# DLRM tower: gathering three more features in the first and the last pair of tiles, and turning chunk 2 earlier

## The chip, the cores and the metric

The kernel runs on one core of one Trainium2 chip. The metric is the device time of one launch in microseconds (us). The kernel before took 443.28 us, the median of three runs (441.07 to 444.11). The profile below is of one further execution of the same program.

Engines are named as in the profile: PE is TensorE's matmul side and PEld its weight loads, DVE is VectorE, ACT is ScalarE, POOL is GpSimd, SP is SyncE; PEq, SPq and ACTq are the sequencers that issue.

## The reference: what is computed

For 2048 samples, 32 embedding tables are looked up (one row of 128 floats each), all pairs of the 32 rows are multiplied to 496 dot products, 16 dense features are appended, and three dense layers follow.

```python
e = jnp.stack([tbl_0[ids[:, 0]], ..., tbl_31[ids[:, 31]]], axis=1)   # 2048 x 32 x 128
z = einsum('bfd,bgd->bfg', e, e)[:, iu, ju]                          # pairs above the diagonal: 496
h = concatenate([z, dense_ctx], axis=1)                              # 512
h = maximum(h @ W_top1 + b_top1, 0)                                  # 512
h = maximum(h @ W_top2 + b_top2, 0)                                  # 256
y = h @ W_top3                                                       # 1
```

Most tables have 1000 rows; others have 1250, 12,500 or 125,000.

## The kernel before, in words

**Tiling.** 128 samples are a tile and two tiles (256 samples) a pair; there are 8 pairs. Pair 0 is written out, pairs 1 to 6 run in a loop, pair 7 ("last") is written out again. A stage of one pair overlaps with the next pair's: the dense layers of pair p run beside the look-ups of pair p+1.

**Two ways to look up.** 19 features are *gathered*: POOL issues one indirect DMA per tile and feature (38 a pair, line 288), which writes 128 rows into one of seven buffers `gathered`. Four features (three in the last) make a *chunk*, so a tile has chunks 0 to 4 and the second tile chunks 5 to 9. PE *turns* a chunk (transposes, line 320) and ACT moves the result to `rows_T` (line 545). The other 13 features have tables of 1000 rows that stay in SBUF, split into a high and a low half: ACT copies (line 625, `table_hi`), DVE subtracts (line 750, `table_lo`). They are *selected*: DVE compares a row of ids, broadcast over the partitions, with row numbers (line 714, `onehot`), PE multiplies the result with the table (line 339) and ACT moves it (line 555). Two features are a *unit*, the thirteenth is unit 6. A unit of two costs 16 compares and 32 matmuls, unit 6 half of that.

**What sets the order.** Each engine's stream is written by hand and waits on semaphores. SP loads tables, id rows and weights: six raw table buffers are reused as DVE's subtraction frees them (`table_ready`), three buffers of id rows as the compares free them (`onehot_ready`). SP's queue is in order, so a load behind such a wait stands too. POOL gathers as far ahead as the seven buffers allow (`chunk_turned`). DVE in pair 0 alternates compares and subtractions, unit by unit, then compares for pair 1 and turns the first products around (`turn_doubles`, line 726). ACT issues two loads of the gather ids at the very start (lines 619 and 620), 128 rows of 19 ids for the first tile and 1920 rows of 19 ids (76 bytes) for the other fifteen.

**Inside one pair** (`to_first_gram` on PE, line 410): chunk 0, unit 2, chunk 1, unit 3, chunks 2 and 3, the previous pair's products (`turn_pairs`, line 373), unit 4, chunk 4, unit 5, chunk 5, unit 6, layer 1 of the previous pair (line 398), the first tile's products (`gram_doubles`, line 359), chunks 6 and 7; then units 0 and 1 of the next pair around chunks 8 and 9, layer 2 (line 406) and the second tile's products (`gram_singles`, line 368). Chunks share two PSUM banks with the products and the layers; chunk 2 and `turn_pairs` both use bank 1, so `turn_pairs` waits until ACT has moved chunk 2.

Of the kernel before, what the change touches and what calls it, by code (L numbers as in the profile page):

```python
# [11 lines left out]
P = 128  # L12
# [21 lines left out]
RAW_SLOTS = 6  # L34

# [38 lines left out]
def dlrm_tower(nc, dense, ids, ids_selected, tables_selected, tables_gathered,  # L74
# [4 lines left out]
    last = n_pairs - 1  # L79
    h1_n, h2_n = w2.shape  # L80
# [3 lines left out]
    with ExitStack() as ctx:  # L84
# [19 lines left out]

        dense_sb = sb("dense_sb", [P, n_tiles, N_DENSE])
# [61 lines left out]
        chunk_in = [[sem(f"chunk_in{b}_{c}") for c in range(NC)] for b in range(2)]  # L167
        hi_ready = sem("hi_ready")
# [37 lines left out]
        def id_loads(u, i, o):  # L206

            per_pair = UNIT_SLOT.count(UNIT_SLOT[u])
            return at(i, o, 16 * per_pair, 16 * UNIT_SLOT[0:u + 1].count(UNIT_SLOT[u]))
# [7 lines left out]
        def _(sp):  # L217
# [49 lines left out]
            with sp.Fori(0, n_pairs - 2) as i:  # L267
                for u in (0, 1, 2, UNITS - 1, *range(3, UNITS - 1)):
                    load_id_rows(i, 2, u)
            sp.wait_ge(out_stored, n_pairs * 16)  # L270

        @block.gpsimd
        def _(pool):
            for p in range(n_pairs):
                for t in range(2):
                    if p == 0 and t == 0:
                        pool.wait_ge(first_ids_in, 16)
                    elif p == 0:
                        pool.wait_ge(tile_ids_in, 16)
                    for c, (first, n) in enumerate(CHUNKS):  # L280
                        earlier = 2 * NC * p + earlier_use(GATHER_SLOT, NC * t + c)
                        if earlier >= 0:

                            pool.wait_ge(chunk_turned, earlier + 1)
                        pool.nop(nofuse=True)
                        for g in range(first, first + n):
                            slot_id = tile_ids[:, 2 * p + t, g:g + 1]
                            nc.gpsimd.indirect_dma_start(  # L288
                                gathered[:, GATHER_SLOT[NC * t + c], g - first, :], None, tables_gathered[g],
# [3 lines left out]
        def _(pe):  # L293
# [29 lines left out]

            def select(i, o, u):
# [5 lines left out]
                elif not known_first(i, o):  # L330
                    pe.wait_ge(sel_moved, at(i, o - 1, UNITS, UNITS - u))
                for j, (v, h, e) in enumerate(ENTRIES):
# [11 lines left out]
                    last_op.then_inc(onehot_used, 1)  # L344

            def gram_waits(i, o, t):
                pe.wait_ge(chunk_moved, at(i, o, 2 * NC, NC * (t + 1)))
                pe.wait_ge(sel_moved, at(i, o, UNITS, UNITS))
# [61 lines left out]
            def to_first_gram(i, o):  # L410
# [4 lines left out]
                turn(i, o, 1)  # L415
                select(i, o, 3)
                turn(i, o, 2)
# [5 lines left out]
                select(i, o, 5)  # L423
                turn(i, o, 5)
                select(i, o, 6)
# [9 lines left out]
            for u in range(UNITS):  # L435
                pe.wait_ge(table_ready, min(2 * u + 2, N_SEL))
# [3 lines left out]
                for cc in ((), (0,), (1,), (2, 3), (4,), (5,), (6, 7))[u]:  # L440
                    turn(0, 0, cc)
            gram_waits(0, 0, 0)
            gram_doubles(0)
            select(0, 1, 0)
            turn(0, 0, 8)
            turn(0, 0, 9)
            select(0, 1, 1)
# [67 lines left out]
            to_first_gram(0, last)  # L515
# [23 lines left out]
        def _(act):  # L539
            def move_chunk(i, o, cc, bank=None):  # L540
# [6 lines left out]
                    work_ps[:, chunk_bank[cc] if bank is None else bank, 0:n, :].rearrange("p f s -> p s f"), ACT.Copy).then_inc(chunk_moved, 1)  # L547

# [43 lines left out]
            def to_first_gram(i, o):  # L592
# [3 lines left out]
                move_chunk(i, o, 1)  # L596
                move_unit(i, o, 3)
                move_chunk(i, o, 2)
# [4 lines left out]
                move_unit(i, o, 5)  # L603
                move_chunk(i, o, 5)
                move_unit(i, o, 6)
# [3 lines left out]
            def step_and_next(i, o):  # L609
                to_first_gram(i, o)  # L610
                for cc in range(6, 2 * NC):
# [9 lines left out]
                          ).then_inc(tile_ids_in, 16)  # L621

# [7 lines left out]
            for u in range(UNITS):  # L630
                for f in range(2 * u + 2, min(2 * u + 4, N_SEL)):
                    split_table(f)
                move_unit(0, 0, u)
                for cc in ((), (0,), (1,), (2, 3), (4,), (5,), (6, 7))[u]:
# [218 lines left out]
```

## Time and profile before

| | us |
|---|---|
| median of three runs | 443.28 |
| the profiled execution, its own time | 443.52 |
| its span in the trace | 441.7 |
| PE busy | 396.4 (90%) |
| DVE busy | 334.3 (76%) |
| POOL busy | 292.8 (66%) |
| ACT busy | 134.6 (30%) |

"Busy" leaves out register, branch, semaphore and DMA-issuing instructions. In the timeline, a row is a start, a length, engine, line, operation, output<-input and a count; in brackets stands how long the engine was idle before it and what ended that. The chain of waits follows the work that ended last back to what released it. The start (some 81 us until pair 1), the loop (some 49.5 us a pair in its later passes) and the last pair (some 58 us) have different limits and are read one by one.

### The profile page before, as it was taken

To read this page: it belongs to the slowest core of one execution; us is meant where nothing else is said; L and a number is where in the kernel's file an instruction comes from. 1 tells how busy PE (TensorE), PEld (TensorE's weight loads), DVE (VectorE), ACT (ScalarE), POOL (GpSimd) and SP (SyncE) were. 2 spreads that over 40 slices of the span, in tenths; PEclk is the share of its full clock that TensorE was granted. 3 is DMA by queue.
4 is the path that set the end of the run, shared out by engine and by line. 5 is a ranking of instruction groups with operands and counts; after the bars stand their busy time and mean duration, and the time that the engine had idled before them with its cause. 6 is when DMAs were issued, how large, how long until landed. Compare 5 with 4: busy or idle time off the path is not lost.

```text
span 441.7 us, 13969 instructions
## 1 busy us (share of the span) xinstructions
PE 396.4 (90%) x5680; PEld 373.7 (85%) x5680; DVE 334.3 (76%) x921; ACT 134.6 (30%) x226; POOL 292.8 (66%) x308
## 2 busy tenths in 40 slices
PE   0556798799979999999999999999999999999987
PEld 0556788798968989899999989899999989899877
DVE  3889999798655986699595977599595978594321
ACT  1343522233212332342223332332223322333232
POOL 5775877777764777577776777677776777677000
PEclk9999899999996999999999999999999999999999
DMA  6999975443351342324542432435323352431000
GB/s 133 242 235 225 192 222 114 77 103 88 82 98 31 96 91 76 89 74 99 89 77 65 103 89 77 88 77 101 85 76 68 104 91 75 87 76 55 7 3 2
DMA packets 32171, 42.65 MB, mean 97 GB/s; under 512 B 11065, under 2 KB 25145, under 8 KB 32146
## 3 DMA queue, kind: packets, MB, share of 16 engines
q1 hardware_dynamic: 20242, 22.20, 24.7%
q0 software_dynamic: 9728, 19.94, 16.8%
q10 hardware_dynamic: 2176, 0.16, 0.4%
q8 instruction: 17, 0.28, 0.2%
q14 instruction: 8, 0.07, 0.0%
HBM read 42.27 MB, written 0.01 MB: 96 GB/s over the span
## 4 chain that ended last, share of the span: by engine, by line
PE 77%; DVE 9%; DMA 7%; issue 3%; ACT 3%; SPq 0%; ACTq 0%; DVEq 0%
PE sel_ps L339 38%; PE work_ps L398 11%; PE gram_ps L359 6%; DVE onehot L714 6%; PE gram_ps L368 6%; PE work_ps L406 6%; DMA w_sb<-tables_selected 6%; PE work_ps L320 5%; PE work_ps L377 2%; ACT rows_T L545 2%; DMA id_rows<-ids_selected 1%; DVE pairs L726 1%; PE work_ps L486 1%; DVE table_lo L750 1%; ACT table_hi L625 0%
## 5 line engine op out<-in xcount | busy, mean ns | idle before, releaser
L288 POOL DMA_INDIRECT gathered<-table,tile_ids x304 | 292.6, 962 | 115.2 <-issue 86.4
L714 DVE TENSOR_SCALAR onehot<-id_rows,row_no 128x256 fp32r<-128x256 int32 x832 | 260.0, 387 | 44.0 <-PE sel_ps L339 34.2
L339 PE MATMUL sel_ps<-onehot,table_hi 125*128 125x256 f32 x832 | 211.5, 293 | 28.3 <-DVE table_lo L750 27.8
L339 PE MATMUL sel_ps<-onehot,table_lo 125*128 125x256 f32 x832 | 206.0, 286 | 0.0
L339 PEld LDWEIGHTS sel_ps<-onehot,table_hi 125*128 125x128 f32 x832 | 162.4, 195 | 30.5 <-DVE table_lo L750 29.2
L339 PEld LDWEIGHTS sel_ps<-onehot,table_lo 125*128 125x128 f32 x832 | 162.6, 195 | 0.0
L555 ACT ACTIVATE rows_T<-sel_ps 128x512 f32<-128x512 f32 (+1 forms) x56 | 35.3, 631 | 120.8 <-PE sel_ps L339 94.6
L726 DVE STREAM_TRANSPOSE pairs<-gram_ps 32x1024 f32<-32x1024 f32 x32 | 39.9, 1246 | 41.3 <-PE gram_ps L359 40.9
L545 ACT ACTIVATE rows_T<-work_ps 128x512 f32<-128x512 f32 (+1 forms) x80 | 51.3, 682 | 53.8 <-PE work_ps L320 53.8
L398 PE MATMUL work_ps<-x,w_sb 128*128 128x256 f32 x224 | 49.5, 379 | 0.0
L398 PEld LDWEIGHTS work_ps<-x,w_sb 128*128 128x128 f32 x224 | 42.0, 190 | 5.5
L320 PE MATMUL work_ps<-ident,gathered 128*128 128x128 f32 x304 | 43.8, 277 | 1.2 <-issue 0.9
L320 PEld LDWEIGHTS work_ps<-ident,gathered 128*128 128x128 f32 x304 | 34.5, 142 | 3.0 <-issue 2.1
L368 PE MATMUL gram_ps<-rows_T 128*32 128x32 f32 x2048 | 26.5, 200 | 7.0 <-issue 5.0
L359 PEld LDWEIGHTS gram_ps<-rows_T 128*64 128x64 f32 x1024 | 30.5, 138 | 2.5 <-issue 2.5
L368 PEld LDWEIGHTS gram_ps<-rows_T 128*32 128x32 f32 x2048 | 22.4, 109 | 11.6 <-issue 10.7
L359 PE MATMUL gram_ps<-rows_T 128*64 128x64 f32 x1024 | 31.6, 223 | 0.0
L406 PE MATMUL work_ps<-x,w_sb 128*128 128x256 f32 x112 | 25.4, 380 | 0.4 <-ACT rows_T L545 0.4
L406 PEld LDWEIGHTS work_ps<-x,w_sb 128*128 128x128 f32 x112 | 20.7, 190 | 3.2 <-ACT rows_T L545 0.6
L573 ACT ACTIVATE x<-work_ps,vectors 128x256 f32<-128x256 f32 x28 | 11.8, 471 | 38.1 <-PE work_ps L398 38.1
L562 ACT ACTIVATE x<-work_ps 128x512 f32<-128x512 f32 x15 | 17.2, 1144 | 6.6 <-PE work_ps L377 6.6
L581 ACT ACTIVATE x<-work_ps,vectors 128x256 f32<-128x256 f32 x14 | 5.9, 471 | 42.3 <-PE work_ps L406 42.3
(42 smaller groups left out, 106.3 us busy)
## 6 DMA issues: line engine op xcount, KB each, us to landing
id_rows<-ids_selected SPq DMA_DIRECT2D x48, 256.0 KB
gathered<-table,tile_ids POOLq DMA_INDIRECT x304, 2.5
w_sb<-tables_selected SPq DMA_DIRECT2D x6, 448.0 KB
x<-tables_selected SPq DMA_DIRECT2D x4, 448.0 KB
pairs<-tables_selected SPq DMA_DIRECT2D x3, 448.0 KB
id_rows<-ids_selected SPq DMA_DIRECT2D x8, 128.0 KB
w_sb<-w SPq DMA_DIRECT2D x1, 1024.0 KB
w_sb<-w SPq DMA_DIRECT2D x1, 512.0 KB
```

The source lines that it names most:

```text
L288: nc.gpsimd.indirect_dma_start(gathered[:, GATHER_SLOT[NC * t + c], g - first, :], None, tables_gathered[g], bass.IndirectOffsetOnAxis(ap= ...
L320: last_op = nc.tensor.transpose(work_ps[:, chunk_bank[cc] if bank is None else bank, g, :], gathered[:, GATHER_SLOT[cc], g, :], ident[:, :])
L339: last_op = nc.tensor.matmul(sel_ps[:, u % 2, e, :], part[0:SEL_P, 2 * u + e, k, :], onehot[0:SEL_P, ONEHOT_SLOT[j], kk, :], start=(e == 0 ...
L359: last_op = nc.tensor.matmul(gram_ps[64 * j:64 * j + 64, 64 * s:64 * s + 64], rows, rows, start=True, stop=True)
L368: last_op = nc.tensor.matmul(singles()[32 * j:32 * j + 32, s, :], rows, rows, start=True, stop=True)
L398: last_op = nc.tensor.matmul(layer_ps(m, n), w1_sb[:, k, first:first + P], x0[:, k, :], start=(k == 0), stop=(k == K1 - 1))
L406: last_op = nc.tensor.matmul(layer_ps(0, n), w2_sb[:, k, n * P:(n + 1) * P], x1[:, k, :], start=(k == 0), stop=(k == K2 - 1))
L545: nc.scalar.activation(rows_T[:, t, :, N_SEL + first:N_SEL + first + n], work_ps[:, chunk_bank[cc] if bank is None else bank, 0:n, :].rear ...
L555: nc.scalar.activation(rows_T[:, :, :, 2 * u:2 * u + n].rearrange("p t s e -> p (t s) e"), sel_ps[:, u % 2, 0:n, :].rearrange("p e s -> p ...
L562: nc.scalar.activation(x0[:, :, t * P:(t + 1) * P].rearrange("p k (s q) -> p k q s", q=4), work_ps[:, bank, :, :].rearrange("p k (q s) -> ...
L714: last_op = nc.vector.tensor_scalar(onehot[:, ONEHOT_SLOT[j], kk, :], unit_ids(u, e), row_no[:, k:k + 1], None, ALU.is_equal)
L726: last_op = nc.vector.transpose(pairs[quadrant, :, :], doubles()[quadrant, :, q % 2, :].rearrange("p s g -> p g s"))
```

## The change

In the first and the last pair only ten features (units 0 to 4) are selected; features 10 to 12 are gathered there instead, three more indirect DMAs per tile out of `tables_selected`, so 12 in all. For these, ACT issues four small loads of ids, one for each of the four tiles concerned (128 partitions of 3 ids, each element by itself, since the ids of one feature lie together), behind the two loads it already had. DVE adds the table's offset to them, in three instructions that become the first of its stream, and `extra_rows_ready` lets POOL gather. The extra chunks go to buffers 6 and 1, PE turns them (`turn_extra`) and ACT moves them (`move_extra`). All 13 tables are still loaded and split, as pairs 1 to 6 select from them; ACT's split of table 12 now stands behind the two extra moves. In all pairs but the first, chunk 2 is turned and moved ahead of unit 3 instead of behind it. In pair 0 it is now alone behind unit 3, and chunk 3 goes with chunk 4 behind unit 4.

```diff
+FLEX = 10
+N_EXTRA = N_SEL - FLEX
+FLEX_UNITS = FLEX // 2
+EXTRA_SLOT = [6, 1]
...
 @block.sync
             load_table(3)
-            load_id_rows(0, 0, UNITS - 1)
             for u in range(2, UNITS - 1):
 
                 load_table(2 * u)
-                load_id_rows(0, 0, u)
+                if u < FLEX_UNITS:
+                    load_id_rows(0, 0, u)
                 load_table(2 * u + 1)
...
 @block.gpsimd
+            def gather_extra(p, t):
+                edge = 2 * (p > 0) + t
+                if t == 0:
+                    pool.wait_ge(extra_rows_ready, 1)
+                    if p > 0:
+                        pool.wait_ge(chunk_turned, 2 * NC * (p - 1) + 9)
+                else:
+                    pool.wait_ge(chunk_turned, 2 * NC * p + 2)
...
+                    if p in (0, last) and t == 1:
+                        gather_extra(p, 0)
+                        gather_extra(p, 1)
...
 @block.tensor
-            def to_first_gram(i, o):
+            def to_first_gram(i, o, edge=False):
                 turn(i, o, 0)
                 select(i, o, 2)
                 turn(i, o, 1)
+                turn(i, o, 2)
                 select(i, o, 3)
-                turn(i, o, 2)
                 turn(i, o, 3)
                 pe.wait_ge(chunk_moved, at(i, o, 2 * NC, 3))
                 turn_pairs(i, o - 1, 1, 1)
                 select(i, o, 4)
                 turn(i, o, 4)
-                select(i, o, 5)
-                turn(i, o, 5)
-                select(i, o, 6)
+                if edge:
+                    pe.wait_ge(x0_ready, at(i, o - 1, 2, 2))
+                    turn_extra(last, 0, 1)
+                    pe.wait_ge(chunk_moved, at(i, o, 2 * NC, 5))
+                    turn_extra(last, 1, 0)
+                    pe.wait_ge(sel_moved, at(i, o, UNITS, FLEX_UNITS + 2))
+                    turn(i, o, 5)
+                else:
+                    select(i, o, 5)
+                    turn(i, o, 5)
+                    select(i, o, 6)
...
 @block.scalar
+            for j, tile in enumerate(EDGE_TILES):
+                act.dma_start(extra_ids[:, j, :], ids_selected[FLEX:N_SEL, tile * P:(tile + 1) * P].rearrange(
+                    "f p -> p f"), allow_slow_non_contiguous=True).then_inc(extra_ids_in, 16)
...
+            move_extra(0, 0, 1)
+            move_extra(0, 1, 0)
+            split_table(N_SEL - 1)
...
 @block.vector
+            dve.wait_ge(extra_ids_in, 64)
+            for f in range(N_EXTRA):
+
+                last_op = nc.vector.tensor_scalar(extra_rows[:, :, f], extra_ids[:, :, f], (FLEX + f) * SEL_ROWS, None,
+                                                  ALU.add)
+            last_op.then_inc(extra_rows_ready, 1)
             dve.wait_ge(row_no_in, 16)
             compare(0, 0, 0)
...
-            for u in range(2, UNITS):
+            for u in range(2, FLEX_UNITS):
                 compare(0, 0, u, (0,))
                 split_table(2 * u)
-                if 2 * u + 1 < N_SEL:
-                    split_table(2 * u + 1)
+                split_table(2 * u + 1)
                 compare(0, 0, u, (1,))
+            for f in range(FLEX, N_SEL):
+                split_table(f)
```

Three places show what moved. The first is the start of DVE's stream (of the kernel before, then of the changed one; `x`, `pairs` and `w_sb` are raw table buffers there).

```order
L699 UNCONDITIONAL_BRANCH [waits barrier_Pool_Activation_PE_DVE_SP_release]
L714 TENSOR_SCALAR onehot<-id_rows,row_no 128x256 [waits id_row_in0,row_no_in]
L714 TENSOR_SCALAR onehot<-id_rows,row_no 128x256 x15
L750 TENSOR_TENSOR table_lo<-pairs,table_hi 125x1024 [waits hi_ready]
L750 TENSOR_TENSOR table_lo<-x,table_hi 125x1024 [waits hi_ready]
```

```order
L787 UNCONDITIONAL_BRANCH [waits barrier_Pool_Activation_PE_DVE_SP_release]
L873 TENSOR_SCALAR extra_rows<-extra_ids 128x4 [waits extra_ids_in]
L873 TENSOR_SCALAR extra_rows<-extra_ids 128x4 x2
L802 TENSOR_SCALAR onehot<-id_rows,row_no 128x256 [waits id_row_in0,row_no_in]
L802 TENSOR_SCALAR onehot<-id_rows,row_no 128x256 x15
```

The three additions stand ahead of everything else on DVE, behind a wait for all four small loads.

The second is SP's stream around the load of the fifth table, in the changed kernel. Ahead of these rows stand the loads of the first id rows and of tables 0 to 3.

```order
L250 DMA w_sb<-tables_selected 112x1024
L251 DMA w_sb<-tables_selected 13x1024
L243 DMA id_rows<-ids_selected 128x2x256 [waits onehot_ready]
L250 DMA w_sb<-tables_selected 112x1024
L251 DMA w_sb<-tables_selected 13x1024
L250 DMA pairs<-tables_selected 112x1024 [waits table_ready]
```

The wait on `onehot_ready` (DVE's first 16 compares) stands behind table 4 as before; what went is the load of unit 6's id rows ahead of table 4.

The third is ACT's stream at the end of pair 0's look-ups, in the changed kernel.

```order
L710 ACTIVATE table_hi<-w_sb 125x1024 [waits table_in11]
L632 ACTIVATE rows_T<-sel_ps 128x256x2 [waits onehot_used]
L616 ACTIVATE rows_T<-work_ps 128x128x4 [waits chunk_turned]
L616 ACTIVATE rows_T<-work_ps 128x128x3 [waits chunk_turned]
L622 ACTIVATE rows_T<-work_ps 128x128x3 [waits extra_turned] x2
L710 ACTIVATE table_hi<-pairs 125x1024 [waits table_in12]
```

Table 12's copy (the last row) now comes behind unit 4's move, chunks 3 and 4 and the two extra chunks; DVE's subtraction for table 12 waits for it, and behind that stand 24 compares for pair 1.

## Rows read from the trace of the kernel before

**Rows 1.** The chain of waits over the whole span, shares by engine.
```profile
PE 77%; DVE 9%; DMA 7%; issue 3%; ACT 3%; SPq 0%; ACTq 0%; DVEq 0%
```

**Rows 2.** Timeline of DVE in pair 0: start, length, operation, count, [idle before].
```profile
7.46 4.99 DVE L714 TENSOR_SCALAR onehot<-id_rows,row_no 128x256 fp32r<-128x256 int32 x16 [7.46 <-DMA id_rows<-ids_selected]
...
50.68 2.40 DVE L750 TENSOR_TENSOR table_lo<-w_sb,table_hi 125x1024 fp32r<-125x1024 f32 x2
53.01 3.77 DVE L714 TENSOR_SCALAR onehot<-id_rows,row_no 128x256 fp32r<-128x256 int32 x12
...
66.72 2.49 DVE L726 STREAM_TRANSPOSE pairs<-gram_ps 32x1024 f32<-32x1024 f32 x2
```

**Rows 3.** Who waited for whom, whole run: total us, times, longest.
```profile
DVE onehot L714 <- DMA id_rows<-ids_selected: 9.4, 2, 7.5
...
DVE table_lo L750 <- ACT table_hi L625: 2.6, 4, 1.1
```

**Rows 4.** DMA queues of the page: ACT's queue; packets, MB, share of 16 engines.
```profile
q10 hardware_dynamic: 2176, 0.16, 0.4%
```

**Rows 5.** View of `tile_ids`: its two loads and the gathers, issue to landing.
```profile
DMA to landing us min/median/max: 1.8/2.5/12.6
```

**Rows 6.** Timeline of ACT and its queue in pair 0.
```profile
1.21 0.47 ACTq L620 DMA_DIRECT2D tile_ids<-ids  x1
...
24.63 1.06 ACT L625 ACTIVATE table_hi<-w_sb 125x1024 fp32r<-125x1024 f32 x1 [1.66 <-DMA w_sb<-tables_selected]
...
57.27 0.63 ACT L555 ACTIVATE rows_T<-sel_ps 128x512 f32<-128x512 f32 x1 [3.85 <-PE sel_ps L339]
57.79 0.73 ACT L545 ACTIVATE rows_T<-work_ps 128x512 f32<-128x512 f32 x1
```

**Rows 7.** Timeline of SP's queue: the load of unit 2's id rows, behind table 4's.
```profile
12.47 0.39 SPq L227 DMA_DIRECT2D id_rows<-ids_selected  x1
```

**Rows 8.** Windows: us, busy PE, PEld, DVE, ACT, POOL, clock, DMA share, GB/s.
```profile
6.00:24.00 18.00, 5.72 (x32) 5.52 (x32) 14.41 (x36) 4.72 (x5) 14.22 (x13) 1.00 1.08 237
```

**Rows 9.** Timeline of POOL: the last pair's gathers of chunk 5 (first) to 9 (last).
```profile
384.75 0.94 POOL L288 DMA_INDIRECT gathered<-table,tile_ids  x1 [2.00 <-PE work_ps L320]
...
407.30 0.95 POOL L288 DMA_INDIRECT gathered<-table,tile_ids  x1 [0.30 <-issue]
```

**Rows 10.** Timeline of PE: chunk 1's turn, the turn behind unit 5; `turn_pairs` in the loop.
```profile
35.16 0.60 PE L320 MATMUL work_ps<-ident,gathered 128*128 128x128 f32 x4
...
57.07 0.60 PE L320 MATMUL work_ps<-ident,gathered 128*128 128x128 f32 x4
...
294.75 0.65 PE L377 MATMUL work_ps<-ident,pairs 128*128 128x128 f32 x4 [0.52 <-ACT rows_T L545]
```

**Rows 11.** Chain of waits, a later pass of the loop: start, length, what.
```profile
284.58 0.65 PE work_ps L320 x4
...
299.56 3.84 PE sel_ps L339 x32
...
303.84 2.01 PE sel_ps L339 x16
```

**Rows 12.** Timeline of DVE in the same pass.
```profile
286.23 1.36 DVE L714 TENSOR_SCALAR onehot<-id_rows,row_no 128x256 fp32r<-128x256 int32 x4 [4.59 <-PE sel_ps L339]
...
292.04 20.06 DVE L714 TENSOR_SCALAR onehot<-id_rows,row_no 128x256 fp32r<-128x256 int32 x64
```

**Rows 13.** Chain of waits: pair 1's unit 2, then the last pair.
```profile
82.08 4.10 PE sel_ps L339 x32
...
383.37 0.60 PE work_ps L320 x4
...
398.40 3.84 PE sel_ps L339 x32
...
404.59 6.91 PE work_ps L398 x32
...
423.34 1.30 PE gram_ps L368 x82
```

More of the change, by code:

```diff
@@ L167, in dlrm_tower @@
         chunk_in = [[sem(f"chunk_in{b}_{c}") for c in range(NC)] for b in range(2)]
+        extra_ids_in = sem("extra_ids_in")
+        extra_rows_ready = sem("extra_rows_ready")
+        extra_in = [sem(f"extra_in{t}") for t in range(2)]
+        extra_turned = sem("extra_turned")
         hi_ready = sem("hi_ready")
@@ L208, in id_loads @@
             per_pair = UNIT_SLOT.count(UNIT_SLOT[u])
-            return at(i, o, 16 * per_pair, 16 * UNIT_SLOT[0:u + 1].count(UNIT_SLOT[u]))
+            n = UNIT_SLOT[0:u + 1].count(UNIT_SLOT[u])
+            if not known_first(i, o):
+                n -= UNIT_SLOT[FLEX_UNITS:].count(UNIT_SLOT[u])
+            return at(i, o, 16 * per_pair, 16 * n)
         def unit_end(u):
@@ L269, in _ @@
                     load_id_rows(i, 2, u)
+            for u in range(FLEX_UNITS, UNITS):
+                sp.wait_ge(id_row_in[UNIT_SLOT[u]], id_loads(u, 0, last))
             sp.wait_ge(out_stored, n_pairs * 16)
@@ L322, in turn, with turn_extra @@
                 last_op.then_inc(chunk_turned, 1)
+            def turn_extra(p, t, bank):
+                pe.wait_ge(extra_in[t], 16 * N_EXTRA * (1 + (p > 0)))
+                for g in range(N_EXTRA):
+                    last_op = nc.tensor.transpose(work_ps[:, bank, g, :], gathered[:, EXTRA_SLOT[t], g, :],
+                                                  ident[:, :])
+                last_op.then_inc(extra_turned, 1)
             def select(i, o, u):
@@ L433, in to_first_gram @@
                 turn(i, o, 7)
-            for u in range(UNITS):
-                pe.wait_ge(table_ready, min(2 * u + 2, N_SEL))
+            for u in range(FLEX_UNITS):
+                pe.wait_ge(table_ready, 2 * u + 2)
                 select(0, 0, u)
@@ L602, in to_first_gram @@
                 move_chunk(i, o, 4)
-                move_unit(i, o, 5)
-                move_chunk(i, o, 5)
-                move_unit(i, o, 6)
+                if edge:
+                    move_extra(last, 0, 1)
+                    move_extra(last, 1, 0)
+                    move_chunk(i, o, 5)
+                else:
+                    move_unit(i, o, 5)
+                    move_chunk(i, o, 5)
+                    move_unit(i, o, 6)
                 move_x1(i, o - 1, 0)
@@ L760, in to_first_gram @@
                 compare(i, o, 4)
-                compare(i, o, 5)
-                compare(i, o, 6)
+                if not edge:
+                    compare(i, o, 5)
+                    compare(i, o, 6)
             def gram0_and_next(i, o):
```

70 lines of the change are left out of this document (51 added, 19 removed).

## The prediction

> **What bounds the kernel now.** I read the chain of waits first, for what the end hangs on; then the timelines of DVE, ACT, SP and POOL in pair 0, since the change works mostly there; then one later pass of the loop on PE and DVE; then the last pair. The reader is to see three stages with different limits.
>
> Over the span the chain is PE's for 77% [rows 1]. The start is not: there DVE sets the pace. Its first compares begin at 7.46, when their id rows land, and it comes to the first products at 66.72 without having waited for them [rows 2]. Its waits in between are few: 2.6 us in four for ACT's copies of tables, and 9.4 − 7.5 = 1.9 us for later id rows [rows 3], together 4.5 us. So whatever delays DVE's first instruction by more than 4.5 us arrives at 66.72 and is carried to pair 1, whose unit 2 starts at 82.08 [rows 13].
>
> A pass of the loop takes 49.4 us (284.58 to 383.37 are two) [rows 11, 13]. Most of it is PE's, but one stretch is DVE's: from 286.23, when PE frees a buffer of compares, DVE works without a gap; its 64 compares from 292.04 take 20.06 us, 0.313 us each, so the 40 of units 4 to 6 are done at 304.6 [rows 12]. PE's unit 6 starts at 303.84 and takes 2.01 us for 16 matmuls, where 32 took 3.84 [rows 11]: it already waits 0.1 us for those compares. POOL needs 1.25 us a gather (384.75 to 407.30 are 18 steps) [rows 9], 47.6 us for the 38 of a pair, a little less than the pass.
>
> **The change part by part.** The sum goes against the profiled execution's own 443.5 us (its span is 441.7); that is 0.2 us over the median 443.28.
>
> *The ids for the extra gathers.* DVE's first instruction now waits for four loads of 384 single ids, 1536 elements, issued on ACT's queue behind the load of 1920 short rows. That load was issued at 1.21 [rows 6] and took the longest time to landing, 12.6 us [rows 5]: 13.8. The new ones come behind it. No row shows such a load, so I bound it. Below: as quick as the smallest load, 1.8 us [rows 5], hence 15.6. By count: 12.6 × 1536 / 1920 = 10.1 us more, 23.9. Above: the packets of ACT's queue need next to no time themselves, 0.4% of 441.7 = 1.8 us of the 16 engines for 2176 packets [rows 4]; what took 12.6 us was waiting for turns beside SP's table loads, which with the gathers keep the DMA engines full (237 GB/s, share 1.08, from 6 to 24 us) [rows 8]. That load ends by itself: behind table 4 SP waits for DVE's first 16 compares, which let it go on at 12.47 before [rows 7] and now come after the ids. Table 4 was ready for ACT at 24.63 [rows 6]; then SP's queue is empty and the ids have the engines almost to themselves, so they land by 24.6 + 2.5 (the median time to landing, [rows 5]) = 27.1. I take **25.0**, between the count and the end of the table loads.
>
> The three additions are put at 0.4 us (their 4 columns cost less than a compare of 256 at 0.31, up to 0.9 together). So the first compares start at 25.4 instead of 7.46, 18.0 later; the 4.5 us of waits go, as every table up to the fifth has landed by then: **+13.5**.
>
> The Trainium skill would have it otherwise: "DMA: Bandwidth & Descriptors", section "Queues, rings and completion order", says that a DMA engine takes turns between queues by whole packets, typically 9 to 17 descriptors from one queue before the next. By that rule, an estimate, the 96 ids of an engine need 6 to 11 turns, some 3 us beside table rows, and land near 17; the sum would be 8 us lower. The trace speaks against it: 120 rows an engine would by that rule have needed at most 14 turns, and they took 12.6 us [rows 5]. It is the first rival below.
>
> *Units 5 and 6 of pair 0.* 24 compares less on DVE at 0.313: **−7.5**. PE's 48 matmuls less lie beside DVE's work and count nothing; nor do the id rows no longer loaded.
>
> *Table 12 on ACT.* Its copy stands behind unit 4's move and the extra chunks. Count from DVE's last compare of unit 4. For unit 5, that compare ended at 55.5 (8 of the 12 from 53.01) [rows 2], PE was on to the turn at 57.07 [rows 10], ACT moved the unit at 57.27 [rows 6]: 1.7 us after. Then 0.5 to the next start and 0.7 for chunk 3 [rows 6], some 0.5 for each of the three chunks of three features with 0.2 for PE's turn between them, and 1.06 for the copy: ready at 5.4 to 5.6. DVE has only two subtractions to do until then, 2.40 us [rows 2]. It waits 3.0 us with 24 compares for pair 1 behind it: **+3.0**.
>
> *POOL.* Pair 0 gathers six features more, 7.5 us, and the second extra chunk waits for chunk 1's turn, which is late with DVE. Chunk 1 is turned 13.5 us later than at 35.8 [rows 10], at 49.3 to 49.6; from there 3 + 19 gathers of 1.25 us and 1 to 2 us for gathers that take longer put the first gather of pair 1 at 78.5. PE can turn chunk 3 of pair 1 when its last gather has landed, 15 × 1.25 + 2.5 = 21.3 us later, and wants it 9.0 us into the pair. So the pair cannot usefully start before 90.8; by DVE it starts at 81 + 13.5 − 7.5 + 3.0 = 90. These are close: **+0.5**. After that POOL needs 47.6 us a pair against 49.4 and gets ahead again.
>
> *Chunk 2 earlier.* It takes away PE's 0.52 us wait for ACT's move [rows 10], 0.6 with the restart. But unit 6 cannot end sooner than DVE's compares allow, which hang on unit 2 [rows 11, 12]. In the later passes it is worth 0 to 0.1; in pair 1 the gathers take it; pair 2 may keep it: **−0.6** for the loop.
>
> *The last pair.* From unit 5 at 398.40 to layer 1 at 404.59 are 6.2 us [rows 13]. In their place come two extra turns, with ACT's moves of unit 4, chunk 4 and both extra chunks between them: 2.4 us until chunk 5 is turned and layer 1 starts. That is −3.8, and chunk 2 gives 0.6. Are the gathers in time? The second extra chunk waits for chunk 1's turn, 5 us into the pair; chunks 5 to 9 then start at 393.0 instead of 384.75, 8.2 later, so the last one starts at 415.5 and lands at 418, 34.6 us into the pair that began at 383.37 [rows 9, 13]. Without waiting, the products behind it would start at 423.34 − 383.37 − 4.6 = 35.4; with turn and move it is 35.6: **−4.4**.
>
> **Sum:** 13.5 − 7.5 + 3.0 + 0.5 − 0.6 − 4.4 = +4.5, 448.0 us: slower by 1.1% than the median. About 1% is what a measurement of this kernel can tell from no change, so 438.8 to 447.7 counts as the same.
>
> **The rivals.**
>
> *The ids come early.* The place is DVE's first wait. Each us earlier is a us gained down to 11.9; from 20.5 on the whole change turns to a gain. At 17, as by the page's rule, 440.0 us. For it: the ids are 6 KB in all. Against it: 12.6 us for 146 KB of short rows while the tables load [rows 5, 8]. The time would then lie inside 1%, or just below at 15.6 (438.6).
>
> *The ids cost nothing,* landing before 11.9 beside the long load: 448.0 − 13.1 = 434.9, faster by 1.9%. It needs them to overtake the load ahead of them on the same queue, for which no row speaks.
>
> *Smaller waits behind them.* ACT's copy of table 12 comes in time after all and chunk 2 pays in every pass (six times 0.6): 448.0 − 3.0 − 3.0 = 442. For it: the semaphore waits are estimates. Against it: ACT runs in order, and unit 6 already waits.
>
> *Gathers bind.* POOL has 12 gathers more, 15 us, and no slack in pair 0. If what I put at 1 to 2 us for longer gathers comes to 4, beside tables that now load later, pair 1 starts 2 to 3 us later: 450.5.
>
> **How the numbers follow.** The forecast, ids between 23.5 and 27, holds 446.5 to 450 and gets 0.54. Early ids 0.16, no cost 0.05, smaller waits 0.12, gathers 0.13. The range leaves out the case without cost, the early edge of early ids and the upper edge of the gathers: 439.0 to 451.0, its likeliest part being 446.5 to 450. Faster by over 1%: 0.05 and 0.05 of early ids, 0.10. Slower by over 1%: 0.34 of the forecast's 0.54 and 0.12 of the gathers, 0.46. Within 1%: 0.44.
>
> **What the profile of the changed kernel would show.** DVE's first row near 25 with an idle time that a DMA of `extra_ids` ended; 17 or less there makes the forecast wrong by the difference. SP's queue empty until DVE's first compares end near 30. One wait of 3 us on DVE for table 12's copy. PE's unit 2 of pair 1 near 91. In the loop, passes as long as before, with `turn_pairs` no longer waiting and unit 6 waiting longer. In the last pair layer 1 starts some 16.6 us after its first turn instead of 21.2. Passes shorter by 0.5 us, or a start without the long first wait, would prove the argument wrong.

## The result and the profile after

The changed kernel takes **455.77 us** (median of four runs, 454.73 to 456.74), the kernel before 443.3: a ratio of 1.029, with a 95% interval of 1.024 to 1.034. The prediction was 448.0, in a range that ended at 451.0. It had the sign right and missed the size. Ratios here and below go by each kernel's fast executions alone, and of e8 and e10 the one that was profiled was a slow one.

The span of the profiled execution is 453.2 us, 11.5 more than before. Cut at three places that both timelines have, the two kernels compare so:

| stretch (us) | before | after | difference | predicted |
|---|---|---|---|---|
| start, to the first matmul of pair 1's unit 2 | 82.08 | 92.58 | +10.5 | +9.5 |
| loop, from there to the last pair's unit 2 | 301.82 | 302.74 | +0.9 | −0.6 |
| last pair, from there to its `gram_singles` | 39.44 | 35.33 | −4.1 | −4.4 |
| tail, from there to the end | 18.36 | 22.55 | +4.2 | 0 |

The chain's shares by engine answer to [rows 1]; DMA and POOL have taken part of what was DVE's (9% before):

```profile
PE 76%; DMA 6%; issue 5%; POOL 5%; DVE 5%; ACTq 1%; ACT 1%; POOLq 0%
```

**The start.** The timeline of DVE and SP's queue in pair 0 (start, length, engine, line, operation, output<-input, count, [idle before]):

```profile
25.07 0.31 DVE L873 TENSOR_SCALAR extra_rows<-extra_ids 128x4 int32<-128x4 int32 x3 [25.07 <-DMA extra_ids<-ids_selected]
25.28 4.98 DVE L802 TENSOR_SCALAR onehot<-id_rows,row_no 128x256 fp32r<-128x256 int32 x16
...
65.90 1.22 DVE L841 TENSOR_TENSOR table_lo<-pairs,table_hi 125x1024 fp32r<-125x1024 f32 x1 [4.03 <-ACT table_hi L710]
67.04 7.51 DVE L802 TENSOR_SCALAR onehot<-id_rows,row_no 128x256 fp32r<-128x256 int32 x24
74.48 2.49 DVE L817 STREAM_TRANSPOSE pairs<-gram_ps 32x1024 f32<-32x1024 f32 x2
```

```profile
11.05 0.76 SPq L251 DMA_DIRECT2D w_sb<-tables_selected  x1
30.29 0.39 SPq L243 DMA_DIRECT2D id_rows<-ids_selected  x1
```

The first DVE row answers to the first of [rows 2]: the ids land at 25.07, and DVE has waited from the beginning. The bracket of 65.90 is the wait for table 12. `turn_doubles` begins at 74.48 instead of 66.72, 7.8 later. SP issues nothing between 11.8 and 30.29, since the load at 30.29 waits for DVE's first compares (12.47 before, [rows 7]). The DMA engines run dry for that. The window from 25 to 30 us has 52 GB/s at a share of 0.19 (last two columns); in the kernel before the same window has 232 GB/s at 1.05:

```profile
25.00:30.00 5.00, 0.00 (x0) 0.00 (x0) 4.93 (x19) 0.00 (x0) 3.78 (x5) 1.00 0.19 52
```

So the other tables come later, beside gathers that come later too. POOL's timeline and then the chain of waits (start, length, what) show what sets the end of the start:

```profile
48.75 1.92 POOL L305 DMA_INDIRECT gathered<-tables_selected,extra_rows  x1 [17.87 <-PE work_ps L365]
...
79.48 0.94 POOL L333 DMA_INDIRECT gathered<-table,tile_ids  x1 [0.30 <-issue]
```

```profile
74.49 5.39 DMA gathered<-table,tile_ids
...
79.92 0.66 PE work_ps L365 x4
80.58 3.83 PE sel_ps L393 x32
...
88.77 1.97 issue
```

POOL stands 17.87 us for chunk 1's turn before the second extra chunk. Chunk 8's last gather takes 5.39 us to land where 2.5 is the median [rows 5], and PE's turn of it at 79.92 is on the chain, not DVE's work. By DVE alone pair 1 would be 7.8 late. The gathers make `turn_pairs` 10.0 late (85.33, 75.33 before), and `gram_singles` behind it, with PE's stop at 88.77, adds 0.5; the kernel before stops there as well, for 1.70 us (see e4). So pair 1 is 10.5 late, as PE's timeline has it ([rows 13]: 82.08):

```profile
92.58 0.57 PE L393 MATMUL sel_ps<-onehot,table_hi 125*128 125x256 f32 x1
```

**The tail.** The chain behind the last gather:

```profile
426.89 2.58 DMA gathered<-table,tile_ids
429.52 0.56 PE work_ps L365 x3
430.65 1.30 PE gram_ps L423 x82
431.94 1.42 PE work_ps L557 x11
433.37 0.88 issue
434.25 0.72 PE work_ps L557 x5
434.96 1.18 PE gram_ps L423 x79
436.14 1.84 issue
438.24 3.53 PE gram_ps L557 x16
```

Before, this code ran without a stop from 423.34 on [rows 13]. Now PE stops twice with nothing that the chain can name ("issue"): for 0.88 us after 11 of the 16 matmuls of a half of layer 1, and for 1.84 within `gram_singles`, after 123 of its 128 matmuls (the chain counts the 79 that lie on it). Behind the second stop 16 matmuls take 3.53 us; the 16 at line 557 at 444.09 take 1.79. The window shows why, in its third last column, the granted clock:

```profile
438.00:442.00 4.00, 4.00 (x24) 3.96 (x24) 1.87 (x3) 0.19 (x1) 0.00 (x0) 0.57 0.02 4
```

0.57 is a mixture of the two levels, 1.2 and 2.4 GHz, mostly the lower one, right after PE stood. The two stops are 2.7 us together. What is behind them, until layer 2 starts, takes some 1.4 us more than in the kernel before, where this stretch also waits for DVE. Together that is the 4.2.

### The profile page after: what moved, and what is told of

Its sections match the earlier page's. It is cut to its first block, busy times and chain, and to the rows that moved or that the text cites. A ratio compares the mean times of both kernels' runs of the same rounds, so it can differ in the third digit from the quotient of the medians.

```text
span 453.2 us, 13777 instructions
## 1 busy us (share of the span) xinstructions
PE 391.8 (86%) x5596; PEld 366.6 (81%) x5596; DVE 317.8 (70%) x876; ACT 134.2 (30%) x226; POOL 302.3 (67%) x320
## 3 DMA queue, kind: packets, MB, share of 16 engines
q1 hardware_dynamic: 19826, 21.81, 23.2%
## 4 chain that ended last, share of the span: by engine, by line
PE 76%; DMA 6%; issue 5%; POOL 5%; DVE 5%; ACTq 1%; ACT 1%; POOLq 0%
PE sel_ps L393 39%; PE work_ps L453 9%; PE work_ps L365 7%; PE gram_ps L423 6%; POOL gathered L333 5%; PE gram_ps L414 5%; PE work_ps L461 5%; DMA extra_ids<-ids_selected 4%; DVE onehot L802 3%; DMA gathered<-table,tile_ids 2%; DVE table_lo L841 2%; PE work_ps L432 1%; ACTq L705 1%; PE gram_ps L557 1%; PE work_ps L557 1%
## 5 line engine op out<-in xcount | busy, mean ns | idle before, releaser
L333 POOL DMA_INDIRECT gathered<-table,tile_ids x304 | 289.7, 953 | 101.5 <-issue 88.5
L802 DVE TENSOR_SCALAR onehot<-id_rows,row_no 128x256 fp32r<-128x256 int32 x784 | 243.6, 386 | 38.7 <-PE sel_ps L393 38.3
L393 PE MATMUL sel_ps<-onehot,table_hi 125*128 125x256 f32 x784 | 201.3, 295 | 38.9 <-DVE table_lo L841 38.3
L393 PE MATMUL sel_ps<-onehot,table_lo 125*128 125x256 f32 x784 | 194.3, 286 | 0.0
L393 PEld LDWEIGHTS sel_ps<-onehot,table_hi 125*128 125x128 f32 x784 | 152.6, 195 | 43.2 <-DVE table_lo L841 39.0
L393 PEld LDWEIGHTS sel_ps<-onehot,table_lo 125*128 125x128 f32 x784 | 152.7, 195 | 0.0
L632 ACT ACTIVATE rows_T<-sel_ps 128x512 f32<-128x512 f32 (+1 forms) x52 | 32.7, 632 | 132.1 <-PE sel_ps L393 104.1
L365 PE MATMUL work_ps<-ident,gathered 128*128 128x128 f32 x304 | 45.0, 279 | 7.8 <-DMA gathered<-table,tile_ids 5.0
L365 PEld LDWEIGHTS work_ps<-ident,gathered 128*128 128x128 f32 x304 | 34.6, 143 | 10.5 <-DMA gathered<-table,tile_ids 5.7
L423 PE MATMUL gram_ps<-rows_T 128*32 128x32 f32 x2048 | 27.9, 200 | 8.8 <-issue 6.6
L423 PEld LDWEIGHTS gram_ps<-rows_T 128*32 128x32 f32 x2048 | 23.2, 109 | 14.0 <-issue 13.4
L305 POOL DMA_INDIRECT gathered<-tables_selected,extra_rows x12 | 12.4, 1030 | 23.8 <-PE work_ps L365 20.7
L650 ACT ACTIVATE x<-work_ps,vectors 128x256 f32<-128x256 f32 x28 | 11.8, 471 | 38.0 <-PE work_ps L453 38.0
## 6 DMA issues: line engine op xcount, KB each, us to landing
w_sb<-tables_selected SPq DMA_DIRECT2D x6, 448.0 KB
x<-tables_selected SPq DMA_DIRECT2D x4, 448.0 KB
pairs<-tables_selected SPq DMA_DIRECT2D x3, 448.0 KB
```

The source lines that it names most:

```text
L305: nc.gpsimd.indirect_dma_start(gathered[:, EXTRA_SLOT[t], f, :], None, tables_selected.rearrange("f p (k d) -> (f p k) d", d=P), bass.Indi ...
L333: nc.gpsimd.indirect_dma_start(gathered[:, GATHER_SLOT[cc], g - first, :], None, tables_gathered[g], bass.IndirectOffsetOnAxis(ap=slot_id, ...
L365: last_op = nc.tensor.transpose(work_ps[:, chunk_bank[cc] if bank is None else bank, g, :], gathered[:, GATHER_SLOT[cc], g, :], ident[:, :])
L393: last_op = nc.tensor.matmul(sel_ps[:, u % 2, e, :], part[0:SEL_P, 2 * u + e, k, :], onehot[0:SEL_P, ONEHOT_SLOT[j], kk, :], start=(e == 0 ...
L423: last_op = nc.tensor.matmul(singles()[32 * j:32 * j + 32, s, :], rows, rows, start=True, stop=True)
L632: nc.scalar.activation(rows_T[:, :, :, 2 * u:2 * u + n].rearrange("p t s e -> p (t s) e"), sel_ps[:, u % 2, 0:n, :].rearrange("p e s -> p ...
```

## The experiments

The last columns are the median of all runs and the ratio to the kernel before (95% interval), which was run again beside each experiment (medians 442.1 to 442.7). The places are those of the table above, from one profiled execution each.

| kernel | unit 2 of pair 1 | unit 2, last pair | tail | time, us | ratio |
|---|---|---|---|---|---|
| before | 82.08 | 383.90 | 18.4 | 443.3 | 1 |
| after | 92.58 | 395.32 | 22.6 | 455.8 | 1.029 (1.024 to 1.034) |
| e1 turn of chunk 2 alone | 81.25 | 383.20 | 18.5 | 442.7 | 0.999 (0.995 to 1.002) |
| e2 first pair alone | 96.16 | 402.56 | 18.7 | 461.1 | 1.041 (1.035 to 1.047) |
| e3 last pair alone | 82.80 | 385.90 | 18.5 | 442.1 | 0.997 (0.993 to 1.001) |
| e4 after, PE's code shifted | 93.05 | 398.16 | 18.4 | 454.1 | 1.026 (1.019 to 1.032) |
| e5 after, no wait for ids | 80.26 | 385.14 | 20.9 | 446.0 | 1.010 (1.002 to 1.018) |
| e6 after, ids first | 90.28 | 397.26 | 21.1 | 453.5 | 1.024 (1.020 to 1.029) |
| e7 after, table 12 earlier | 93.25 | 396.33 | 21.5 | 454.4 | 1.027 (1.020 to 1.034) |
| e8 after, other buffers | 94.80 | 401.41 | 21.0 | 456.6 | 1.024 (1.015 to 1.034) |
| e9 all remedies | 81.06 | 383.94 | 18.4 | 440.3 | 0.994 (0.990 to 0.997) |
| e10 after, weights late | 102.22 | 404.35 | 23.2 | 458.4 | 1.034 (1.027 to 1.042) |
| e11 e9 with half the shift, weights late | 81.34 | 381.88 | 18.8 | 441.8 | 0.998 (0.995 to 1.001) |

### e1: the turn of chunk 2 alone

```diff
 (in the kernel before, PE; ACT's moves likewise)
                 turn(i, o, 1)
+                turn(i, o, 2)
                 select(i, o, 3)
-                turn(i, o, 2)
```

> The kernel before with chunk 2 turned and moved ahead of unit 3, and nothing else. Theory: the loop's passes hang on DVE's compares for units 4 to 6, so PE only waits later for the same thing; loop 301.9 us +-0.6 from pair 1's unit 2 to the last pair's, time 443 (442.4 to 443.9). Rival (the turn of the pairs really gains 0.6 in each pass): 439.5 to 440.5.

442.68 us, a ratio of 0.999, and 301.95 us for the loop. The wait of `turn_pairs` for ACT [rows 10] is gone and the loop is no shorter (301.82 before): the first pass is 0.4 us longer, the second 0.3 shorter, the other four agree within 0.1. PE waits later for the compares [rows 11, 12]. In a later pass of the changed kernel it is unit 5 that shows this, as twice 8 matmuls take 1.22 us each, the pace of DVE's four compares, where the 16 ahead of them took 2.00:

```profile
210.73 2.00 PE sel_ps L393 x16
...
212.76 1.22 PE sel_ps L393 x8
...
214.02 1.22 PE sel_ps L393 x8
```

### e2 and e3: one edge alone

```diff
 (e2: the changed kernel, last pair as before)
-            to_first_gram(0, last, True)
+            to_first_gram(0, last)
-                    if p in (0, last) and t == 1:
+                    if p == 0 and t == 1:
 (e3: the changed kernel, first pair as before; DVE's additions behind pair 0's work)
-                    if p in (0, last) and t == 1:
+                    if p == last and t == 1:
```

> The changed kernel with the last pair as before (19 gathered, 13 selected); the first pair and the turn of chunk 2 stay. Theory: start +10.8, loop +0.6, last pair 0 to -0.6, tail from the singles to the end near the old 18.4 us unless PE's code lies badly again: 454 to 455, so that the last pair's part of the change brought no gain at all net of its tail. Rival (first pair's cost is less and the tail carries it): 449 to 451.

> The changed kernel with the first pair as before; only the last pair gathers 22, and DVE adds the offsets to the ids behind pair 0's work. Theory (the tail's 4.2 us of stops and halved clock come from where PE's code lies, not from the work): singles start 4 us earlier than before and the tail is between 18.4 and 20 us, 439 to 441. Rival (the tail's loss belongs to a last pair that waits for gathers): tail 22.5, 443.3 to 444.

e3: the last pair's singles begin at 421.18, 35.3 us after unit 2 (39.4 before), and the tail is 18.5. So the last pair's gain of 4.1 us is real, and the 4.2 us in the changed kernel's tail did not belong to it. In time little is left, 442.1 instead of 439 to 441, and an interval that holds 1. The profiled execution lost 0.7 at the start and 1.3 in the loop, 1.2 of it in the first pass, where PE's stop in pair 1's `gram_singles` is 4.48 us long (3.32 before; such stops are the matter of e4).

e2 missed: 461.1 instead of 454 to 455. Its tail is 18.7, but its start is 3.6 us longer than the changed kernel's and its first pass 4.0 longer, though PE's and POOL's instructions are the same up to the loop. POOL's timeline shows a difference where the second extra chunk is issued:

```profile
49.58 5.45 POOL L305 DMA_INDIRECT gathered<-tables_selected,extra_rows  x1 [18.58 <-PE work_ps L365]
55.33 2.66 POOL L305 DMA_INDIRECT gathered<-tables_selected,extra_rows  x1 [0.30 <-issue]
```

A gather that takes POOL 0.94 us elsewhere took 5.45 and 2.66, beside table loads (230 GB/s, share 1.08, from 50 to 60 us). From there the gathers carry the lateness: the chain has two that land after 6.83 us (issued at 69.56) and 5.22 us (103.36). Unit 0 of pair 1 between them takes 5.95 us for its 32 matmuls, where 3.84 is usual, as part of it runs at the lower clock. Why the changed kernel itself got through the same place with one gather of 1.92 stays open.

### e4: shifting PE's code

```diff
+            pe.wait_ge(row_no_in, 16)
+            for _ in range(84):
+                nc.tensor.matmul(gram_ps[0:32, 0:SEL_K], row_no[:, 0:1].to_broadcast([P, 32]), row_no[:, :], start=True, stop=True)
             for u in range(FLEX_UNITS):
                 pe.wait_ge(table_ready, 2 * u + 2)
```

> The changed kernel with 84 tiny matmuls (result unused) at the very start of PE's program, where PE stands idle until 30 us: they shift PE's later code by 84 weight loads and 84 matmuls, as many as the last pair's code stood later in the kernel before (48 + 48 - 12). Theory (PE's instruction fetch, a matter of where the code lies): the stops of 0.88 and 1.84 us between 431 and 438 go, the 16 matmuls behind them take 1.8 to 2.0 us, tail 18.4 to 18.9, time 451 to 452.2. Rival (the stops and the halved clock belong to the work of the last pair): tail 22.5, time 455.5 to 456.

The padding came out twice as long as meant, 168 matmuls and as many weight loads, in time that PE has nothing to do. PE's timeline at the start, then the chain at the end:

```profile
2.45 9.13 PE L500 MATMUL gram_ps<-row_no 128*32 128x8 f32 x168 [2.45 <-DMA row_no<-row_numbers]
```

```profile
433.44 1.30 PE gram_ps L423 x82
434.74 1.98 PE work_ps L560 x16
436.72 1.39 PE gram_ps L423 x100
438.13 1.26 DVE pairs L828
```

Both stops and the lower clock are gone, with the last pair's work unchanged: tail 18.4. The theory holds for the tail. The time missed (454.1, not 451 to 452.2), since the shift made a new stop of 2.40 us in pair 0's `gram_doubles` at 67.71, and the gathers behind it gave 2.8 us more until the last pair.

The other kernels bear it out. In e5 to e8 PE's instructions lie where the changed kernel has them, and all four stop after just 11 of those 16 matmuls and 123 of those 128 singles, with quite different starts. In e5:

```profile
421.77 1.42 PE work_ps L552 x11
423.20 0.81 issue
424.00 0.72 PE work_ps L552 x5
424.72 1.18 PE gram_ps L418 x79
425.89 1.56 issue
```

e10, which adds waits to PE's code, stops one matmul earlier at both places, after 10 (1.38 us) and 122 (2.00); e2, e3, e4, e9 and e11, whose code lies elsewhere, stop at neither place, and for 0.4 us at most within these singles. The page of the changed kernel has a queue for instructions, 16 packets with 0.26 MB in all, so 16 KB each:

```profile
q8 instruction: 16, 0.26, 0.2%
```

The trace has these packets by time, and that settles what PE stops for. Two of them took from 431.65 to 432.69 and from 435.74 to 436.68, and PE went on at 434.25 and 437.98, 1.56 and 1.30 us after their ends. It is the same everywhere: in the 13 traces of the table PE stops 42 times for 0.6 us or more with "issue" as the only reason, and each time it goes on 1.2 to 1.6 us after the end of such a packet. Between the two stops of the tail lie just 128 weight loads and 128 matmuls, 256 instructions. So PE stops for its instructions, at places that recur by count and not by what the code does.

The kernel before has two such stops, too, in the `gram_singles` of pair 0 (1.70 us) and of pair 1 (3.32 us, in the loop's first pass; at the same instruction of the five later passes there is none). The changed kernel has both after the same number of matmuls, 597 and 1337, though other work stands ahead of them; the kernels with padding stop in pair 0 after 725, which is 128 more. The stop in pair 0, of the kernel before and of the changed one:

```profile
79.68 1.32 PE L368 MATMUL gram_ps<-rows_T 128*32 128x32 f32 x101 [1.70 <-issue]
```

```profile
90.73 1.06 PE L423 MATMUL gram_ps<-rows_T 128*32 128x32 f32 x59 [1.97 <-issue]
```

The Trainium skill, "Runtime: NRT & Kernel Launch", section "Instruction fetch mechanics", says that instructions come in blocks of 16 KiB while the engine executes, and that the cost of crossing a block is mostly hidden. The size agrees with the queue's row. Mostly hidden agrees as well, as 12 of the changed kernel's 16 packets came without such a stop; the other four cost 7.4 us, where 128 loads and 128 matmuls of `gram_singles` pass in 1.30 us and one packet takes 0.9 to 1.3.

### e5 and e6: the wait for the ids

```diff
 (e5: ids as three more columns, three tables given by themselves)
-        "ids": ids[:, gathered],
+        "ids": ids[:, gathered + selected[FLEX:]],
-            dve.wait_ge(extra_ids_in, 64)
 (e6: the four small loads moved)
             act.dma_start(tile_ids[:, 0, :], ids[0:P, :]).then_inc(first_ids_in, 16)
+            for j, tile in enumerate(EDGE_TILES):
+                act.dma_start(extra_ids[:, j, :], ...)
             act.dma_start(tile_ids[:, 1:, :], ...)
```

> The changed kernel with the three extra ids as columns 20 to 22 of the gather ids (the two loads it already had), and tables 10 to 12 given a second time by themselves, so that no small loads, no additions and no wait at the head of DVE are left. Theory (the wait for the ids costs the start its 10 to 13 us): DVE's first compares at 7.5, chunk 1's turn and with it the second extra gather near 36 instead of 48.75, unit 2 of pair 1 at 80 to 83 instead of 92.8, tail as bad as before (22.5, PE's code lies where it lay): 443 to 446. Rival (the start hangs on POOL's twelve more gathers whatever DVE does): 450 or more.

> The changed kernel with the four small loads of ids ahead of the load of 1920 rows on ACT's queue instead of behind it. Theory (each DMA engine serves this queue one piece at a time between SP's table rows, in the order of issue): the ids land at 12 to 17 us instead of 25, tile_ids behind them at 20 to 27, early enough for POOL's second tile at 27.4; DVE's first compares at 12 to 17, unit 2 of pair 1 at 82 to 87, 445 to 450. Rival (single elements land only when the table loads have run out, whatever stands ahead of them): ids at 24 to 26, 455 to 456.

e5: DVE's first compares at 7.54, the second extra chunk issued at 35.86 after a wait of 3.30, unit 2 of pair 1 at 80.26. That is 12.3 us earlier than in the changed kernel and 1.8 earlier than before, so the wait for the ids is what the start lost. The time, 446.0, is at the upper end of the forecast, as the tail is still 20.9 and the first pass 1.2 longer than before, with a stop of PE of 4.28 us in it (3.32 before).

e6: the ids land at 15.54, within the theory's 12 to 17. The view of `extra_ids` in e3, where DVE does not wait and SP goes on loading tables, is the counterpart; there the same loads behind the long one took up to 24.4 us:

```profile
DMA to landing us min/median/max: 16.1/18.7/24.4
```

So the order on the queue and the table loads beside it decide when they land, as the prediction had it. But of 9.5 us only 2.3 reached pair 1, and the time is 453.5 instead of 445 to 450. POOL now issues the second extra chunk 8.4 us earlier, into the table loads:

```profile
40.33 5.43 POOL L305 DMA_INDIRECT gathered<-tables_selected,extra_rows  x1 [9.06 <-PE work_ps L365]
46.07 4.07 POOL L305 DMA_INDIRECT gathered<-tables_selected,extra_rows  x1 [0.30 <-issue]
```

and the chain waits 10.21 us for its third gather (50.44), which is to be turned ahead of pair 0's products.

### e7, e8 and e10: the other steps of the start

```diff
 (e7: ACT copies table 12 ahead of unit 4's move)
-                for f in range(2 * u + 2, 2 * u + 4):
+                for f in range(2 * u + 2, 2 * u + 4 + (u == FLEX_UNITS - 1)):
 (e8: buffers in pair 0)
+FIRST_SLOT = [0, 1, 2, 3, 4, 0, 1, 2, 3, 4]
+def extra_slot(p, t):
+    return (5, 6)[t] if p == 0 else (6, 1)[t]
 (e10: SP)
+            for u in (2, UNITS - 1, 3):
+                load_id_rows(0, 1, u)
             sp.wait_ge(table_ready, N_SEL)
+            sp.wait_ge(chunk_turned, 9)
```

> The changed kernel with ACT's copy of table 12 ahead of unit 4's move instead of behind the extra moves. Theory as it stands after the comparison (at the start the gathers and their landing set the end, DVE is 3 us ahead of them): DVE's 4.0 us wait goes, the time stays, 454.5 to 456. Rival (the step of the prediction, +3.0 on the path): 451.5 to 453.

> The changed kernel with other buffers in pair 0: the extra chunks go to 5 and 6, which are free, chunk 6 to 1, 8 to 3 (so POOL no longer stands still for chunk 1's turn before the second extra chunk, but before chunk 5 for chunk 0's turn and before chunk 6 for chunk 1's). The ids' wait and the copy of table 12 stay. Theory (gathers bind the start by 3 us over DVE): POOL's first gather of pair 1 at 72 to 75 instead of 79.5, unit 2 of pair 1 at 89.5 to 91 instead of 92.8, time 452.5 to 454. Rival (DVE binds, gathers lie beside it): 455 to 456.

> The changed kernel with the loads of the dense layers' weights behind chunk 8's turn (before: issued at 67 us, while pair 0's last gathers run), id rows of units 2, 6 and 3 ahead of them, and the wait for the weights at layer 1 instead of ahead of the loop. Theory (at the start the gathers' landing beside the weights sets the end, 5.4 us instead of 2.5): chunk 8's last gather lands in 2.5 to 3.5 us, unit 2 of pair 1 at 89.5 to 91 instead of 92.6, where DVE is next; time 452.5 to 454. Rival (the landing is long because POOL's queue is, or another engine binds the start): 455 to 456.

e7 is a test of +3.0: the wait for ACT is gone, and DVE reaches `turn_doubles` only 0.9 us earlier, because it now stands 3.75 us at the next place, the first compares for pair 1: their id rows, which SP issued at 58.92, land at 66.02. In the changed kernel they land at 66.55, half a us before DVE asks for them. Pair 1 starts no earlier. Its chain shows what took the gain: tables done earlier let SP issue the weights at 62.38 instead of 67.15, and a gather issued at 64.84 landed 10.05 us later.

```profile
66.11 7.53 DVE L801 TENSOR_SCALAR onehot<-id_rows,row_no 128x256 fp32r<-128x256 int32 x24 [3.75 <-issue]
```

```profile
64.84 10.05 DMA gathered<-table,tile_ids
```

e8 misses on its mechanism in the execution that was profiled, its longest (459.5 us). POOL gathers the second extra chunk at 31.12, as meant, but its next two gathers hold it for 9.85 and 7.04 us, and pair 1's first gather comes at 84.14, not at 72 to 75:

```profile
44.76 9.85 POOL L330 DMA_INDIRECT gathered<-table,tile_ids  x1 [10.10 <-PE work_ps L362]
54.91 7.04 POOL L330 DMA_INDIRECT gathered<-table,tile_ids  x1 [0.30 <-issue]
```

Its two shortest executions, 452.2 and 454.1, have no trace and lie about where the theory put them, so e8 decides nothing; the ratio cannot tell it from the changed kernel. e10 brought nothing, 455.0 at best instead of 452.5 to 454; in its profiled execution, the longest (464.7), the second extra chunk was held for 5.44 and 4.07 us and landed 9.95 us after its last issue. Moving one load away from the gathers does not help where others fill the engines; that the weights alone were at fault is not borne out.

### e9 and e11: all remedies together

e9 is e5, e7, e8 and e4's padding in one; e11 has half the padding and e10's order of loads besides.

> All of these together: ids with the gather ids, the other buffers in pair 0, ACT's copy of table 12 earlier, and the 84 tiny matmuls at PE's start that shift its later code. Theory: DVE begins the first products 7 to 8 us earlier than in the kernel before, then the gathers bind (44 of 1.25 us for pair 0 and 16 for chunk 3 of pair 1, landing near 85): unit 2 of pair 1 at 76 to 78.5 (82.1 before); last pair 4 us shorter, tail 18.4 to 18.9: 433.5 to 437, faster than both. Rival (selecting less and gathering more only moves the bound to POOL): 440 to 443.

> The kernel with all the remedies again, but half the tiny matmuls at PE's start (42 instead of 84: with 84 PE stood still for 3.03 us in the first products of pair 0), and the weights behind chunk 8's turn. Theory: no stop in pair 0's first products and gathers that land in 2.5 us, so unit 2 of pair 1 at 76 to 78.5 instead of 81.1; tail 18.4 to 18.9 if the shift is as harmless as before's; 434 to 437. Rival (PE's code has a stop somewhere at any shift, some 3 us): 439 to 441.

e9 is the only one faster than the kernel before, by 0.6% (0.3 to 1.0), at 440.3 us instead of the 433.5 to 437 expected. That is less than the 1% which the prediction took as no change. Its tail and last pair are as meant (18.4; 35.4). Its start is not: DVE begins `turn_doubles` at 62.77, 4 us ahead of the kernel before, and pair 1 starts 1.0 ahead, since PE stops in pair 0's `gram_doubles`. e11, 441.8 instead of 434 to 437, has no such stop there and one of 3.87 us in pair 0's `gram_singles`, as its rival said. One row each, of the chains of e9 and e11:

```profile
59.25 3.03 issue
```

```profile
76.16 3.87 issue
```

## Why the prediction was wrong

*What bounds the kernel:* right for the loop and, of the start, for DVE's head. That DVE alone set the start's pace was true of the kernel before only.

*The ids, +13.5:* they landed at 25.07 for 25.0, so near by luck, as the bounds were 23.9 and 27.1. e3 and e6 show that they come by their place in the queue and by how long the table loads go on. By the Trainium skill, "DMA: Bandwidth & Descriptors", section "Queues, rings and completion order", with 9 to 17 descriptors of a queue in a turn, they were estimated near 17; the trace does not agree, with 25.07. Its packets show why the ids were slower: from 11 to 20 us ACT's queue moved 746 pieces of four bytes beside 795 packets of SP's, about one for one, where from 5 to 7 us it had moved 1098 rows of 76 bytes beside 128, 8.6 for one. (In e6, with the ids first, it was 1183 beside 342 from 5 to 12 us.) What they cost DVE was 11.3 us and not 13.5: the last compare of unit 4 ends at 59.54 instead of 48.26. The 4.5 us of waits went as foreseen, and 2 us more came from DVE itself, whose compares took 2.18 us for eight at 32.45, while POOL stood, and 2.52 at 16.18 in the kernel before, while POOL gathered. What the step left out is that SP stands as well. It named the empty queue, but not that the tables would then come beside the second extra chunk.

*The compares, −7.5, and table 12, +3.0:* the wait was 4.0 instead of 3.0, and the 24 compares went. With the ids' step the prediction makes 9.0 for DVE; measured, 11.3 − 7.5 + 4.0 is the 7.8 by which `turn_doubles` came later. But e7 shows that the +3.0 does not stand on the path by itself: without the wait, the landing of pair 1's id rows took its place.

*POOL, +0.5:* **the first step that failed**, by size. The prediction placed pair 1's first gather at 78.5 (79.48 in the trace) and put long gathers at 1 to 2 us. The trace lost 2.2 us beyond DVE's 7.8 to chunk 8's gather and 0.5 within `gram_singles`, 2.7 in all; e2 and e6 met longer ones, single gathers that held POOL for 2.7 to 5.5 us and landed after 5 to 10 (up to 9.9 us on POOL in e8's profiled execution). The rival "gathers bind" had the mechanism, with 2 to 3 us and a chance of 0.13, and belonged into the forecast.

*Chunk 2, −0.6:* nothing over the loop (e1: 0.999). The reason given, DVE's compares, holds in the later passes; of the gain allowed in pair 2, e1's trace has 0.3 in that pass, and the first pass takes it back.

*The last pair, −4.4:* −4.1 until the singles, by the steps given. But the sum ended there: **the second step that failed, and the larger one,** is the tail, put at nothing without a reason; it was to stay at its 18.4. It cost 4.2 us and took the whole gain, by PE's two stops for instructions and the clock behind them. e4 removes them with the last pair's work unchanged, and e3 has the same last pair without them.

Together: 1.0 at the start, 1.5 in the loop, 0.3 in the last pair and 4.2 in the tail are the 7.0 us between +4.5 and +11.5. What stays open is why a gather beside table loads is held in one kernel and not in another, why an instruction packet comes too late at one place and not at another, and the 0.9 us of the loop, which by pass is +0.1, +0.3, +0.3, 0.0, −0.1 and +0.4.

## What to carry to other kernels

A wait put at the head of one engine also stops the queue that is fed through that engine: look at what is loaded later for it and at what that then runs beside. Where code is cut out of or put into an engine's stream, everything behind it moves against the places where PE stops for instructions, and such a stop can fall on short, dense ones. No shift tried here was free of it: compare the "issue" rows, before and after, before putting a gain or a loss down to the work. If ids or other small data are needed, bring them with a load that is there already rather than element by element.

## What the runs showed of the hardware

- Four loads of 384 single elements kept ACT's queue issuing for 7.7 us behind the long load (4.1 us ahead of it, e6). Behind it they landed 16 to 24 us after their issue while tables loaded (the changed kernel, e3), ahead of it 7 to 13.
- Beside table loads, ACT's queue moved about one four-byte piece for each packet of SP's (746 beside 795; 3.5 for one in e6), but 8.6 rows of 76 bytes.
- An indirect gather, 0.94 us on POOL, took up to 5.45 us there when table loads filled the DMA engines (e2, share 1.08; 9.85 us in e8).
- PE stopped at the same instruction, for 0.6 to 1.3 and 1.6 to 1.8 us, in five kernels with the same code, 256 instructions apart, and ran on without a stop when 168 tiny matmuls stood ahead.
- All 42 stops of this kind in the 13 traces end 1.2 to 1.6 us after a 16 KB packet of the instruction queue.
